# Probability tiles with a 129th column that holds the floor, in the first of four attention blocks

**Profile.** One profiled execution on the slowest core, in us unless ns is written; L12 is line 12 of the kernel. 1 busy time (PEld: TensorE's weight loads), 2 busy tenths in 40 slices (PEclk: granted clock), 3 DMA queues, 4 the chain that ended last, 5 costly groups with the idle time before them and its releaser, 6 DMA issues. The chain is left out here.

```text
span 1984.9 us, 28970 instructions
## 1 busy us (share of the span) xinstructions
PE 1842.5 (93%) x10418; PEld 1549.8 (78%) x10418; DVE 1493.6 (75%) x2828; ACT 610.4 (31%) x1712; POOL 576.3 (29%) x304
## 2 busy tenths in 40 slices
PE   7999999999999999996968987879889999999996
PEld 6888888888888888885856655666688888888885
DVE  5687787777777787776456874779688888888885
ACT  4212222122221222212014653441234433344330
POOL 6422222222212222211140005325343333333320
PEclk9999999999999999997989998989999999999998
DMA  4101111111110111101010003001010100011001
GB/s 166 56 11 41 47 49 46 49 46 49 46 48 2 45 49 46 50 14 61 19 43 1 1 1 96 21 13 58 32 33 33 42 32 32 32 38 36 32 11 54
DMA packets 29878, 78.43 MB, mean 40 GB/s; under 512 B 3856, under 2 KB 10704, under 8 KB 29424
## 3 DMA queue, kind: packets, MB, share of 16 engines
q1 hardware_dynamic: 29808, 77.50, 11.6%
HBM read 75.39 MB, written 2.10 MB: 39 GB/s over the span
## 5 line engine op out<-in xcount | busy, mean ns | idle before, releaser
L370 POOL TENSOR_TENSOR l0x_comb<-l0x_neg,l0x_bias 128x1024 f32<-128x1024 f32 x32 | 76.3, 2383 | 446.2 <-DVE l0x_probs L688 325.1
L610 ACT ACTIVATE l0x_probs_t<-bank 128x512 f32<-128x512 f32 x32 | 19.1, 597 | 535.7 <-PE bank L480 535.7
L2360 POOL TENSOR_TENSOR l3x_q<-l3x_q,l3x_cross 128x512 f32<-128x512 f32 x64 | 89.7, 1407 | 199.6 <-DVE l3x_q L1549 199.6
L38 PE MATMUL bank<-l0x_w_v_hi,ctx_lo 128*128 128x256 f32 x512 | 144.9, 283 | 0.0
L36 PE MATMUL bank<-l0x_w_v_hi,ctx_hi 128*128 128x256 f32 x512 | 144.9, 283 | 0.0
L37 PE MATMUL bank<-l0x_w_v_lo,ctx_hi 128*128 128x256 f32 x512 | 144.9, 283 | 0.0
L596 ACT ACTIVATE l0x_probs<-l0x_probs,l0x_top 128x128 f32<-128x128 f32 x256 | 99.1, 388 | 104.4 <-DVE l0x_top L694 104.4
L362 POOL TENSOR_TENSOR l0x_w_qk_lo<-l0x_raw_qk,l0x_w_qk_hi 128x1024 fp32r<-128x1024 f32 x31 | 74.8, 2413 | 151.5 <-ACT l0x_w_qk_hi L603 151.5
L2491 ACT ACTIVATE l3x_probs<-l3x_probs,l3x_top 128x128 f32<-128x128 f32 x256 | 99.1, 389 | 37.4 <-DVE l3x_top L2560 37.4
L36 PE MATMUL bank<-l0x_qin_hi,l0x_w_qk_hi 128*128 128x512 f32 x256 | 107.6, 420 | 3.1 <-DVE l0x_qin_lo L828 1.6
L36 PE MATMUL bank<-l3x_qin_hi,l3x_w_q_hi 128*128 128x512 f32 x256 | 105.9, 413 | 3.1 <-PEq L119 3.1
(11 more groups left out here) (465 smaller groups left out, 5393.5 us busy)
## 6 DMA issues: line engine op xcount, KB each, us to landing
l0x_raw_qk<-L_qk_dram SPq DMA_DIRECT2D x31, 512.0 KB, 5.1
l0x_raw_v<-L_v_dram SPq DMA_DIRECT2D x16, 512.0 KB, 5.6
l0x_raw_o<-L_o_dram SPq DMA_DIRECT2D x16, 512.0 KB, 5.7
l3x_raw<-L_q_dram SPq DMA_DIRECT2D x16, 512.0 KB, 3.5
l3x_raw<-L_o_dram SPq DMA_DIRECT2D x16, 512.0 KB, 3.4
kv_raw<-L_kv_dram SPq DMA_DIRECT2D x8, 512.0 KB, 3.5
l0x_ctx_raw<-ctx_t_dram SPq DMA_DIRECT2D x4, 512.0 KB, 5.8
x<-x_dram SPq DMA_DIRECT2D x8, 256.0 KB, 8.1
```

The costliest lines, as they stand in the source:

```text
L38: return pe.matmul(out, lhs[1], rhs[0], start=False, stop=stop)
L370: pool.tensor_tensor(comb[:, :, :], neg[:, :, :], bias[:, j:j + 1, :].to_broadcast([P, B, P]), ALU.add).then_inc(comb_ready, 1)
L610: act.activation(probs_t[:, 0:BH, :], bank[6][:, :].rearrange("p (b n) -> p b n", b=BH), ACT.Copy).then_inc(t_act, 1)
L2360: pool.tensor_tensor(dst[:, part], dst[:, part], cross[n][:, :], ALU.add).then_inc(rotated, 1)
```

**Old kernel.**

| what | value |
|---|---|
| time, median of 3 runs | 1974.92 us (1973.38 to 1979.88) |
| the profiled execution: its own time, its span | 1986.62 us, 1984.9 us |
| busy share of the span: PE, PEld, DVE, ACT, POOL | 93%, 78%, 75%, 31%, 29% |
| 90 to 810 us, within the first attention: PE busy | 705.8 of 720 us |
| the same stretch: DVE, POOL busy | 555.6, 185.6 us |

**Task.**

```python
x = x + _L0_xattn_ref(_layernorm(x), ctx_4096, mask, position_bias, ln_weight, w_q, w_k, w_v, w_out)
# in it, for every batch and each of 32 heads:
#   scores = q @ k.T + position_bias[head]; masked entries do not count
#   probs  = softmax(scores)            # 128 x 128 a batch and head
#   heads  = probs @ v; the heads together are multiplied by w_out
```

**Modification.** The two probability tiles get a 129th column for every batch. VectorE writes the floor into it once a head, before the biased scores go into the other 128 columns; the row maximum runs over all 129 columns and is negated by the reduction itself. The separate floor on the maximum is dropped, and so is the bound on the row sum; the reciprocal reads the sum directly. Exponentials, multiplication and transposes use columns 0 to 127.

```diff
-        probs = [sb("probs0", [P, B, P]), sb("probs1", [P, B, P])]
+        probs = [sb("probs0", [P, B, P + 1]), sb("probs1", [P, B, P + 1])]
...
-                            mm = pe.transpose(bank[6 + half][:, y * P:(y + 1) * P], probs[j][:, half * BH + y, :],
+                            mm = pe.transpose(bank[6 + half][:, y * P:(y + 1) * P], probs[j][:, half * BH + y, 0:P],
                                               core.ident[:, :])
...
                 def add_bias(h, j):
                     dve.wait_ge(comb_ready, h + 1)
                     wait(dve, t_full, 2 * (h - 1))
+                    dve.memset(probs[j][:, :, P:P + 1], FLOOR)
                     for half in range(2):
                         part = slice(half * BH, (half + 1) * BH)
                         dve.wait_ge(scores_full, 2 * h + half + 1)
-                        dve.tensor_tensor(probs[j][:, part, :], bank[4 + half][:, :].rearrange("p (b n) -> p b n", b=BH),
+                        dve.tensor_tensor(probs[j][:, part, 0:P], bank[4 + half][:, :].rearrange("p (b n) -> p b n", b=BH),
                                           comb[:, part, :], ALU.add).then_inc(scores_read, 1)
                     dve.wait_ge(scores_read, 2 * h + 2)
                     wait(dve, exp_done, B * h)
-                    dve.tensor_reduce(top[:, :], probs[j][:, :, :], AX.X, ALU.max).then_inc(top_raw, 1)
-                    dve.wait_ge(top_raw, h + 1)
-                    dve.tensor_scalar(top[:, :], top[:, :], FLOOR, -1.0, ALU.max, ALU.mult).then_inc(top_ready, 1)
+                    dve.tensor_reduce(top[:, :], probs[j][:, :, :], AX.X, ALU.max, negate=True).then_inc(top_ready, 1)
 
                 def normalise(h, j):
                     dve.wait_ge(exp_done, B * (h + 1))
-
-                    dve.tensor_scalar_max(inv_sum[:, :], row_sum[:, :], 1e-30).then_inc(sum_ok, 1)
-                    dve.wait_ge(sum_ok, h + 1)
-                    dve.reciprocal(inv_sum[:, :], inv_sum[:, :]).then_inc(inv_done, 1)
+                    dve.reciprocal(inv_sum[:, :], row_sum[:, :]).then_inc(inv_done, 1)
                     dve.wait_ge(inv_done, h + 1)
-                    dve.tensor_tensor(probs[j][:, :, :], probs[j][:, :, :],
+                    dve.tensor_tensor(probs[j][:, :, 0:P], probs[j][:, :, 0:P],
                                       inv_sum[:, :].rearrange("p (b o) -> p b o", o=1).to_broadcast([P, B, P]),
                                       ALU.mult).then_inc(probs_ready, 1)
```

More of the change, by code:

```diff
@@ L255, in l0_attention @@
         ring_full, ring_drained = sem("ring_full"), sem("ring_drained")
-        scores_full, scores_read, top_raw, top_ready = (sem("scores_full"), sem("scores_read"), sem("top_raw"),
-                                                        sem("top_ready"))
-        exp_done, sum_ok, inv_done, probs_ready = sem("exp_done"), sem("sum_ok"), sem("inv_done"), sem("probs_ready")
+        scores_full, scores_read, top_ready = sem("scores_full"), sem("scores_read"), sem("top_ready")
+        exp_done, inv_done, probs_ready = sem("exp_done"), sem("inv_done"), sem("probs_ready")
         t_full, t_act, t_dve = sem("t_full"), sem("t_act"), sem("t_dve")
```

**Outcome.** The edit saved 1.0% of the run time.

The changed kernel takes 1958.87 us (median of 5, 1958.03 to 1961.42); the kernel before, timed beside it, 1977.43 us (median of 5, 1973.38 to 1981.61). The ratio is 0.9895, 95% interval 0.9879 to 0.9910: 18.6 us faster. The profiled execution of after took 1959.41 us, with a span of 1957.7 us.

A forecast was written before the change was run, and what follows sets the result against it. The prediction took TensorE to set the pace in the first attention, waiting only for VectorE's copy of transposed probabilities. 1974.9 - 12 (middle waits) - 2 (first and last heads) gave about 1961 us, range 1955 to 1970.

The forecast's parts named there:

- TensorE paces this stretch and waits only for the copy: Between 100 and 820 us, first attention: TensorE's only wait shown is for VectorE's copy of transposed probabilities, 13.8 us in 11 waits.
- the floor is on the path and the bound on the sum is not: Per head: the floor (1300 ns) precedes the awaited copy; the sum's bound (1824 ns) precedes work TensorE covers with other matmuls.
- the 98 forecast: VectorE, over 32 heads: some 98 us gained by dropping both small operations, but VectorE has slack.
- the small operations wait out GpSimd: VectorE's floor and sum bound: eight elements don't explain 1300 and 1824 ns; they last until GpSimd's running operation ends.
- The cost of the 129th column: VectorE, each head: a memset of eight strided elements and eight more elements in the reduction, about 0.07 us.
- The strongest way to the other side: Strided memset waits for GpSimd, 129-column rows slow exponentials and transposes: 1980 us; chances: within 0.3% 0.13, slower 0.04.
- the middle stretch: Between 100 and 820 us: dropping the floor before the copy saves most of 13.8 us of TensorE waits, say 12.
- the first and last heads: Outside 100 to 820 us: the chain through exponentials and normalising is less covered, an estimated 1 to 3 us gained.

**Why the prediction was right.**

The main cause: in the kernel before, a floor on eight row maxima per partition took 1300 ns instead of 172 ns, because GpSimd's addition of bias and mask for the next head ran beside it; behind the floor stood VectorE's copy of transposed probabilities, and TensorE, the pacing engine, waited for that copy. Most of the waiting comes from few heads: between 100 and 820 us five floors of 2.27 to 2.33 us, each started together with an addition that had been late for want of its position bias, made 10.8 of 13.8 us of waits. The change removes the floor, and TensorE's waits for the copy fall from 18.1 to 1.1 us. With nothing altered but the moment at which GpSimd's addition starts, both operations still in place, the kernel took 1961.81 us, ratio 0.9906.

- **That TensorE paces this stretch and waits only for the copy** was right: from 90 to 810 us it is busy for all 720 us after the change, 705.8 us before.
- **That the floor is on the path and the bound on the sum is not** was right. Without the floor but with the bound on the sum the kernel took 1959.37 us, ratio 0.9899; with the floor back and the bound on the sum gone it took 1982.56 us, ratio 1.0017. Taking out the bound on the sum, the longer of the two operations (58.4 of 100.0 us), brings nothing measurable by itself. VectorE's busy time fell by 114.2 us, not by the 98 forecast, chiefly because the multiplication became shorter too; that didn't matter to the time either.
- **That the small operations wait out GpSimd** was right, and shown for the floor: 1300 ns on average beside GpSimd's addition, 172 ns when that starts after it. The average hides the heads that matter: the floors ran from 171 to 2326 ns. The Trainium skill, page "SBUF — State Buffer", section "Who interferes with whom", lists `tensor_scalar` among the operations that can take the ports VectorE shares with GpSimd, where whichever starts second waits for the other to finish, and says that a reduction on this chip never does. The trace agrees: in the head at 394 us the floor, which started second, ended 0.03 us after GpSimd's addition. All 32 reductions took 1219 to 1222 ns, 24 of them with that addition beside them for over 1 us, and the last one, which started while GpSimd was at a subtraction, took 1220 ns; the additions took 2383 ns on average, against 2377 ns where they started only behind the floor.
- **The cost of the 129th column**, forecast at 0.07 us a head on VectorE, was 65 ns for the memset and 8 ns for the reduction. The strongest way to the other side, a memset that waits for GpSimd as the floor did, didn't happen: all 32 took 65 ns. But GpSimd ran no operation during any of them, so no run here shows what such a memset does beside one.
- **The size was short**: 14 us were forecast (12 from the middle stretch, 2 from the first and last heads), 18.6 measured. In the profiled pair all 13.8 us of waits between 100 and 820 us went, not 12, and of the waits outside that stretch 3.2 of 4.3 us, not 2. And the sum had no term for TensorE's clock. That the time itself came within 2.1 us of the 1961 forecast is in part luck: the 14 us were taken from 1974.92 us, the median of three runs of the kernel before, which became 1977.43 us with two more.

The clock, in the profiled execution before: the mean granted clock of four stretches of 10 us (stretch, length, TensorE busy and matmuls, granted clock, then transfers):

```profile
60.00:70.00 10.00, 7.01 (x30) 0.72 0.00 0
70.00:80.00 10.00, 10.00 (x53) 0.94 0.01 2
...
480.00:490.00 10.00, 9.86 (x40) 0.83 0.35 130
...
590.00:600.00 10.00, 7.98 (x32) 0.83 0.54 196
```

and its timeline around the longest wait:

```profile
65.33 2.07 PE L35 MATMUL bank<-l0x_probs_t,l0x_v_a 128*128 128x128 f32 x8 [2.99 <-DVE l0x_probs_t L717]
...
70.19 0.63 PE L37 MATMUL bank<-l0x_qin_lo,l0x_w_qk_hi 128*128 128x512 f32 x1
70.61 0.63 PE L38 MATMUL bank<-l0x_qin_hi,l0x_w_qk_lo 128*128 128x512 f32 x1
...
73.47 0.39 PE L37 MATMUL bank<-ctx_lo,l0x_w_qk_hi 128*128 128x512 f32 x1
73.70 0.39 PE L38 MATMUL bank<-ctx_hi,l0x_w_qk_lo 128*128 128x512 f32 x1
```

Around a wait of 2.99 us the clock fell, and behind it TensorE ran for some microseconds at the lower of its two levels, 1.2 GHz: matmuls of one shape start 0.42 us apart (70.19, 70.61) and 0.23 us apart once it is back at 2.4 GHz (73.47, 73.70). The four stretches lose 0.28 + 0.06 + 0.17 + 0.17 of 10 us, 6.8 us, of which some 0.4 us lie within the wait. Of the five waits of over 2 us further on, the two at 480 and 592 us were followed by the lower clock, the other three weren't. After the change, where the wait in the first head is 0.66 us, the same stretch looks like this:

```profile
60.00:70.00 10.00, 9.34 (x50) 1.00 0.00 0
```

and the eight windows from 90 to 810 us all have a granted clock of 1.00. In the last head of the kernel before the clock fell once more (0.69 and 0.96 from 890 to 910 us, 3.5 us), which after the change it didn't do in the stretch that answers to it (1.00 and 1.00 from 860 to 880 us); why isn't settled. The busy times of the whole span, before and after, give the sum:

```profile
PE 1842.5 (93%) x10418; PEld 1549.8 (78%) x10418; DVE 1493.6 (75%) x2828; ACT 610.4 (31%) x1712; POOL 576.3 (29%) x304
...
PE 1832.3 (94%) x10418; PEld 1543.4 (79%) x10418; DVE 1379.4 (70%) x2796; ACT 611.0 (31%) x1712; POOL 604.2 (31%) x304
```

TensorE was busy 10.2 us less for the same number of matmuls, which fits the 6.8 + 3.5 us of lower clock, and idle 17.0 us less (142.4 and 125.4 us), which fits the waits; together that is the 27.2 us between the spans.

The profiled execution of before was 9.2 us over its median, so the 18.6 us between the medians split otherwise, and no trace shows how. An estimate from the mean granted clock on record for each run: the runs of the kernel before at 1977.43 and 1979.73 us had 0.971 and 0.972, the changed kernel's at 1958.87 us had 0.974. Over their spans (1975.7, 1978.0 and 1957.1 us) that is 4 to 7 us lost to the clock, give or take 2 us for the rounding, which leaves some 12 to 16 us for waits.

**What to carry to other kernels.**

A tiny `tensor_scalar` on VectorE, from SBUF to SBUF, can cost as much as what GpSimd is doing at that moment; look at its shortest and longest instance (171 and 2326 ns here), and at what ends when it ends. The mean of 1300 ns hid that five instances of over 2.2 us made most of the pacing engine's waits. Before taking such operations out, ask which of them stands in front of something the pacing engine awaits: here one of two carried the whole gain, and moving GpSimd's competing work behind it, by one changed wait, brought nearly the same. Whether an earlier load of the position bias, which would keep the addition from starting with the floor, brings most of the gain wasn't tried. Count short waits of TensorE with what they may do to its clock, not only with their own length.

**What the runs showed of the hardware that was not expected.**

The contention didn't go away with the bounds, part of it changed sides. The timeline of after around a multiplication:

```profile
387.50 2.40 POOL L361 TENSOR_TENSOR l0x_w_qk_lo<-l0x_raw_qk,l0x_w_qk_hi 128x1024 fp32r<-128x1024 f32 x1 [3.99 <-ACT l0x_w_qk_hi L602]
...
389.10 0.19 DVE L696 RECIPROCAL l0x_inv_sum<-l0x_row_sum 128x8 f32<-128x8 f32 x1
389.32 1.66 DVE L698 TENSOR_TENSOR l0x_probs<-l0x_probs,l0x_inv_sum 128x1024 f32<-128x1024 f32 x1
389.86 3.38 POOL L361 TENSOR_TENSOR l0x_w_o_lo<-l0x_raw_o,l0x_w_o_hi 128x1024 fp32r<-128x1024 f32 x1
```

In this head the multiplication now starts while GpSimd's first subtraction is ending and takes 1.66 us (3.14 us in the corresponding head before; 2182 ns is the mean after), and GpSimd's next subtraction, 2.40 us at other times, shows 3.38 us: it began 1.12 us before the multiplication ended at 390.98. In sum the multiplications fell by 23.3 us (93.1 to 69.8) and GpSimd's busy time rose by 27.9 us (576.3 to 604.2); neither reached TensorE. The reciprocal, of the same shape as the bound on the sum, took 0.19 us while GpSimd was busy, so not every tiny operation waits.
